# A graph network's tail: x added by VectorE instead of by identity products, ScalarE scaling part of it, and new instruction orders

### What does this kernel compute?

```python
def L0(r, e, A):                       # e and A are both adj
    g = exp(coeff * (e[..., None] - offsets) ** 2)          # 64 offsets
    h = ssp(einsum('bijg,fg->bijf', g, W1) + b1)
    Wf = (einsum('bijf,gf->bijg', h, W2) + b2) * A[..., None]
    rf = einsum('bjd,fd->bjf', r, Wa)
    y = einsum('bjf,bijf->bif', rf, Wf * A[..., None])
    y = ssp(einsum('bif,df->bid', y, Wd1) + bd1)
    return einsum('bid,ed->bie', y, Wd2) + bd2

def L1(x, adj):
    adj = adj + eye
    d = adj.sum(2) ** -0.5                                  # 0 where infinite
    return (d[:, :, None] * adj * d[:, None, :]) @ (x @ weight) + bias

x = layernorm(x + L0(x, adj, adj))
x = layernorm(x + L1(x, adj))
```

### Which lines change?

For the graphs of tails 0 and 1 (`SCALED`, graphs 0 to 5) `residual` multiplies by the centred weight alone, 128 columns. x comes a second time, node-major (`nodes`, 384 KB a core), GpSimd adds a bias row that a new product (`row_product`) makes, and VectorE adds the result to the bank (`whole`). ScalarE writes U and the normalized output of these graphs; VectorE computes only their factors and shifts. Tails 2 and 3 are as before. The orders of all engines, the banks (`STAYS`), `FIRST_SUM`, `LAST_SUM` and the order of stores are new. Two filler products (`idles`) stand in TensorE's opening.

```diff
-STORES = [0, 2, 1, 3]
+STORES = [0, 3, 2, 1]
...
-LAST_SUM = [(3, 1), (4, 1), (5, 0), (5, 1)]
+LAST_SUM = [(3, 0), (4, 0), (5, 0), (5, 1)]
...
+            eng.dma_start(XN[:, :, :].rearrange("p (b a) c -> p b (a c)", a=2), nodes.rearrange("(b p) c -> p b c", p=P)).then_inc(s_nodes, 16)
...
+            def row_product():
...
+                eng.matmul(bank("rowsr")[:, 0:P], BD2X.broadcast_to([P, P]), ident, start=True, stop=True).then_inc(fills("rowsr"), 1)
...
 residual
-                    eng.matmul(bank(stay)[:, bass.ts(j, 2 * P)], XTB[:, g, :], PAIR[:, 2:4, :], start=j == 0, stop=False,
-                               skip_group_check=True)
+                    if t in SCALED:
+                        eng.matmul(twin(t, 2 * b + j)[1], XTB[:, g, :], WGC, start=j == 0, stop=False, skip_group_check=True)
...
 TensorE, the opening
             spread(0)
-            degrees(0)
+            idles("turnd0", 1)
+            turn("direct", 0)
+            idles("E1", 1)
+            spread(1)
             lin1(0)
-            degrees(1)
             project(0)
-            centred()
-            turn("direct", 0)
             project(1)
             starts(0)
-            spread(1)
-            lin2(0, 1)
+            degrees(0)
+            degrees(1)
+            lin1(1)
...
 TensorE, from the last lin1 on (after)
+            lin1(5)
             tail_lin1(0)
+            residual(0, 1)
+            lin2(4, 1)
+            lin2(4, 0)
             residual(0, 0)
+            messages(4, 1, 1)
+            messages(4, 0, 1)
             tail_lin2(0, 0)
             tail_lin2(0, 1)
             tail_lin1(1)
             residual(1, 0)
+            lin2(5, 1)
+            tail_lin2(1, 0)
+            lin2(5, 0)
+            messages(4, 0, 3)
+            messages(0, 1, 3)
+            messages(5, 1, 3)
+            tail_out(0)
+            messages(4, 0, 2)
+            messages(0, 1, 2)
+            tail_lin1(3)
             messages(5, 0, 2)
+            tail_out(1)
+            residual(3, 0)
             tail_lin1(2)
+            tail_lin2(3, 0)
             residual(2, 0)
             tail_lin2(2, 0)
+            tail_out(3)
+            tail_out(2)
             count_bad()
...
 ScalarE
+            def act_support(t):
+                eng.wait_ge(*done(t, "scales"))
+                for b, graphs in enumerate(pairs(t)):
+                    for j, g in enumerate(graphs):
+                        last = eng.activation(U[:, g, :], twin(t, 2 * b + j)[1], ACT.Copy, scale=scales[:, g:g + 1])
+                    last.then_inc(empties(f"R{t}{b}"), 1)
+
+            def act_norm2(t):
+                eng.wait_ge(*done(t, "shifts"))
+                for g in TAIL_GRAPHS[t]:
+                    last = eng.activation(OUT[:, g, :], R2[:, g, :], ACT.Identity, bias=shifts[:, g:g + 1], scale=rstd[1][:, g:g + 1])
+                last.then_inc(act_tail[t], 1)
...
 VectorE
+            def whole(t):
...
+                    last = eng.tensor_tensor(R1[:, mine, :], rows_, XNB[:, mine, :], ALU.add)
...
 VectorE, the end of its order (after)
+            stats_of(3, 1)
             sum2(2)
+            moments_of(3, 1)
             stats_of(2, 1)
+            norm2(1)
             moments_of(2, 1)
+            norm2(3)
+            norm2(2)
             keep_verdict()
...
 GpSimd
+            def node_features(h):
...
+                eng.tensor_tensor(XNB[:, mine, :], XN[:, mine, :], BROW[:, :].unsqueeze(1).broadcast_to([P, mine.stop - mine.start, P]),
+                                  ALU.add).then_inc(s_xnb, 1)
```

More of the change, by code:

```diff
@@ L92 @@
 LISTED = ["match", "value", "edge"]
+SCALED = (0, 1)
 TAIL_DVE = ["stats1", "moments1", "U", "stats2", "moments2", "norm2"]
 TAIL_ACT = ["log", "root1", "rstd1", "root2", "rstd2"]
+SCALED_DVE = ["whole", "stats1", "moments1", "scales", "biased", "stats2", "moments2", "shifts"]
+SCALED_ACT = ["log", "root1", "rstd1", "root2", "rstd2", "norm2"]
+NODES = len([t for t in TAIL_OF if t in SCALED])
 DENSE = 4
@@ L411, in bd_product @@
                 eng.matmul(bank("bdp")[:, 0:P], WD2T, BD1S.broadcast_to([P, P]), start=True, stop=True).then_inc(fills("bdp"), 1)
+            def row_product():
+                wait(eng, *vacant("rowsr"))
+                eng.wait_ge(s_ident, 1)
+                eng.wait_ge(*taken("bdp"))
+                eng.matmul(bank("rowsr")[:, 0:P], BD2X.broadcast_to([P, P]), ident, start=True, stop=True).then_inc(fills("rowsr"), 1)
             def centred():
@@ L517, in tail_out @@
                 eng.wait_ge(s_AI, TAIL_GRAPHS[t][0] // GRAPHS + 1)
-                eng.wait_ge(dve_tail[t], at(TAIL_DVE, 0, "U"))
+                if t in SCALED:
+                    for b in range(len(pairs(t))):
+                        eng.wait_ge(*taken(f"R{t}{b}"))
+                else:
+                    eng.wait_ge(*done(t, "U"))
                 for j, g in enumerate(TAIL_GRAPHS[t]):
@@ L565, in _ @@
[L565 to L570, removed]
+            look_up(0, 1, 0)
+            lin2(0, 1)
+            look_up(0, 0, 0)
+            messages(0, 0, 0)
+            look_up(0, 0, 1)
+            look_up(0, 1, 1)
+            lin1(2)
+            look_up(1, 1, 0)
+            look_up(1, 0, 0)
+            look_up(1, 1, 1)
+            lin2(1, 0)
+            lin2(1, 1)
+            turn("list", 0)
@@ L571, in _ @@
+            centred()
+            look_up(1, 0, 1)
+            bd_product()
+            spread(3)
+            messages(0, 1, 1)
+            messages(1, 0, 0)
+            lin2(2, 0)
+            turn("list", 1)
+            lin1(3)
+            spread(4)
+            row_product()
+            lin2(2, 1)
+            messages(1, 1, 0)
+            spread(5)
+            lin1(4)
+            messages(2, 1, 1)
             messages(2, 0, 0)
+            lin2(3, 1)
             lin2(3, 0)
-            messages(2, 1, 1)
@@ L574, in _ @@
-            lin2(3, 1)
+            folded()
+            messages(3, 1, 0)
             messages(3, 0, 0)
[L576 to L579, removed]
+            lin1(5)
             tail_lin1(0)
+            residual(0, 1)
+            lin2(4, 1)
+            lin2(4, 0)
             residual(0, 0)
-            lin1(4)
-            residual(0, 1)
+            messages(4, 1, 1)
+            messages(4, 0, 1)
             tail_lin2(0, 0)
@@ L762, in _ @@
             eng.preload_act_table_set("natural_log_exp_and_others")
-            negatives(0)
             make_choose()
             squares(0)
+            gauss(0)
+            copy_turned("direct", 0)
             exp_bias()
-            gauss(0)
-            negatives(1)
+            squares(1)
+            gauss(1)
+            exp1(0, 0)
+            exp1(0, 1)
+            copy_features(0)
+            lay_b2(0, 1)
+            log1(0, 0)
+            distance(0, 0)
             copy_degrees(0)
-            exp1(0, 1)
+            copy_features(1)
@@ new lines, in _ @@
+            distance(0, 2)
+            exp1(1, 1)
+            distance(1, 0)
+            distance(0, 3)
+            squares(2)
+            exp1(1, 0)
+            distance(1, 1)
+            copy_listed(0, 1, 0)
+            gauss(2)
+            distance(1, 2)
+            copy_listed(0, 0, 0)
+            copy_listed(0, 0, 1)
+            copy_listed(0, 1, 1)
+            distance(1, 3)
+            log1(1, 0)
+            lay_b2(1, 0)
+            lay_b2(1, 1)
+            log1(1, 1)
+            copy_listed(1, 1, 0)
@@ L818, in _ @@
+            copy_turned("list", 1)
+            negatives(1)
+            exp1(3, 1)
+            squares(4)
+            copy_product("rowsr", BROW[:, :])
+            gauss(4)
             exp1(3, 0)
-            lay_b2(3, 0)
             log1(3, 0)
-            exp1(3, 1)
             lay_b2(3, 1)
             log1(3, 1)
[L824 to L828, removed]
+            lay_b2(3, 0)
             squares(5)
-            log2(0)
@@ L831, in _ @@
             gauss(5)
             exp1(4, 0)
+            copy_product("wp", WDG)
+            exp1(4, 1)
+            log1(4, 0)
             lay_b2(4, 1)
-            log1(4, 0)
+            copy_y(0)
             lay_b2(4, 0)
-            exp1(4, 1)
+            log1(4, 1)
+            exp2(0)
+            log2(0)
             exp1(5, 1)
-            log1(4, 1)
-            scale(0, 0)
             exp1(5, 0)
+            log1(5, 1)
             lay_b2(5, 0)
-            log1(5, 1)
+            lay_b2(5, 1)
@@ L847, in _ @@
             log2(1)
-            scale(0, 1)
+            scale(0, 0)
+            act_support(0)
+            copy_y(3)
+            scale(1, 0)
+            act_support(1)
+            negatives(0)
+            exp2(3)
             copy_y(2)
+            log2(3)
             exp2(2)
             log2(2)
[L852 to L855, removed]
+            scale(0, 1)
+            scale(3, 0)
+            scale(1, 1)
             scale(2, 0)
-            scale(3, 0)
+            act_norm2(0)
+            scale(3, 1)
             scale(2, 1)
```

(179 more changed lines are left out.)

142 lines of the change are left out of this document (41 added, 101 removed), and 16 rows, old and new, of the table STAYS.

### What did one profiled run look like?

One profiled execution on the slowest core, in us unless ns is written; L12 is line 12 of the kernel. 1 busy time (PEld: TensorE's weight loads), 2 busy tenths in 40 slices (PEclk: granted clock), 3 DMA queues, 4 the chain that ended last, 5 costly groups with the idle time before them and its releaser, 6 DMA issues.

```text
span 70.1 us, 1441 instructions; the slowest of 8 cores (68.4 to 70.1 us)
## 1 busy us (share of the span) xinstructions
PE 60.8 (87%) x393; PEld 47.4 (68%) x393; DVE 54.0 (77%) x276; ACT 48.4 (69%) x113; POOL 16.2 (23%) x45
## 2 busy tenths in 40 slices
PE   2939999999999999999999999999999999982000
PEld 1139819885998849794999753858999999641000
DVE  3149999689999999989999970034999975899900
ACT  0727649999999899998980299997982356633600
POOL 6889130780000000000001999500000000020000
PEclk9999999999999999999999999999999999999655
DMA  0959940000000000000000000000000003000040
GB/s 0 185 102 247 278 146 6 0 0 0 0 9 0 0 5 0 0 0 0 9 5 0 0 0 0 0 0 0 0 0 9 0 0 144 6 5 0 17 142 9
DMA packets 2314, 2.32 MB, mean 33 GB/s; under 512 B 248, under 2 KB 1920, under 8 KB 2304
## 3 DMA queue, kind: packets, MB, share of 16 engines
q1 hardware_dynamic: 2144, 2.14, 12.2%
q10 hardware_dynamic: 160, 0.07, 0.3%
HBM read 1.68 MB, written 0.52 MB: 31 GB/s over the span
## 4 chain that ended last, share of the span: by engine, by line
PE 81%; DVE 7%; DMA 5%; issue 1%; ACT 1%
PE bank L463 17%; PE bank L480 16%; PE bank L454 10%; PE bank L403 7%; PE bank L501 5%; DMA diag_rows_sb<-diagonal 5%; PE bank L510 4%; PE bank L390 4%; PE bank L492 3%; PE bank L431 3%; PE bank L373 3%; PE bank L520 2%; DVE R L1098 2%; PE bank L440 1%; DVE OUT L1105 1%
## 5 line engine op out<-in xcount | busy, mean ns | idle before, releaser
L463 PE MATMUL bank<-later_weights,H 128*128 128x128 f32 x96 | 13.0, 282 | 0.0
L463 PEld LDWEIGHTS bank<-later_weights,H 128*128 128x128 f32 x96 | 11.5, 191 | 2.1 <-issue 1.7
L480 PE MATMUL bank<-hot,Z 128*128 128x128 f32 x80 | 10.8, 278 | 0.0
L480 PEld LDWEIGHTS bank<-hot,Z 128*128 128x128 f32 x80 | 9.9, 192 | 0.2
L677 ACT ACTIVATE EX<-bank,first_weights 128x512 f32<-128x512 f32 x12 | 8.2, 689 | 1.5 <-PE bank L454 1.5
L685 ACT ACTIVATE H<-EX,halfc 128x512 f32<-128x512 f32 x12 | 8.6, 722 | 0.0
L1356 POOL TENSOR_SCALAR XTB<-XT,cols 128x512 f32<-128x512 f32 x2 | 3.1, 1578 | 22.8 <-DVE packed_list L911 22.8
L454 PE MATMUL bank<-G,first_weights 64*128 64x512 f32 x24 | 7.7, 724 | 0.0
L1021 DVE TENSOR_SCALAR hot<-OFF,ranks,squareD 128x128 f32<-128x128 f32 x24 | 7.2, 362 | 0.0
L692 ACT ACTIVATE bank<-b_rows 128x512 f32<-128x512 f32 x12 | 7.2, 599 | 0.0
L1038 DVE TENSOR_TENSOR Z<-bank,rows 128x512 f32<-128x512 f32 (+1 forms) x10 | 5.8, 577 | 1.1 <-PE bank L463 1.1
(11 more groups left out here) (153 smaller groups left out, 125.1 us busy)
## 6 DMA issues: line engine op xcount, KB each, us to landing
XT<-x_features SPq DMA_DIRECT2D x2, 256.0 KB, 5.5
A<-adjT SPq DMA_DIRECT2D x2, 128.0 KB, 2.8
A<-adjT SPq DMA_DIRECT2D x1, 256.0 KB, 6.2
out_nodes<-OUT SPq DMA_DIRECT2D x1, 256.0 KB, 2.0
later_weights<-weights SPq DMA_DIRECT2D x1, 192.0 KB, 5.8
later_weights<-w2a SPq DMA_DIRECT2D x1, 128.0 KB, 4.6
out_nodes<-OUT SPq DMA_DIRECT2D x1, 128.0 KB, 1.7
first_weights<-first SPq DMA_DIRECT2D x1, 102.0 KB, 3.9
```

What stands on the lines that cost most here:

```text
L463: last = eng.matmul(bank(stay)[:, bass.ts(p, P)], H[i][:, bass.ts(p, P)], W2T, start=False, stop=p == SLOTS - 1, skip_group_check=True)
L480: last = eng.matmul(bank(stay)[:, bass.ts(g - TAIL_GRAPHS[t][0], P)], Z[u][i][:, p, :], scatter(u, i, p), start=begins, stop=False, skip_g ...
```

### How long did it take before?

| | us |
|---|---|
| median of 3 runs | 71.53 (71.39 to 72.69) |
| profiled execution, its own time | 71.82 |
| its span, slowest core (all cores) | 70.1 (68.4 to 70.1) |
| TensorE busy | 60.8 (87%) |
| VectorE busy | 54.0 (77%) |
| ScalarE busy | 48.4 (69%) |
| GpSimd busy | 16.2 (23%) |

### What did the forecast say?

TensorE was taken to bound the kernel to 61.36 us, then VectorE; 0.3 us gained in the gap-free part, but a later tail put the last store at 66.7 (66.73 before): 71.2 us, range 69.6 to 72.9.

### Did it help?

Change in run time: -0.53%.

| | us |
|---|---|
| after, median of 20 runs | 71.41 (70.69 to 72.49) |
| before, median of 20 runs beside them | 71.79 (71.07 to 72.69) |
| ratio after to before | 0.9947 (95% interval 0.9922 to 0.9973) |
| profiled execution, its own time | 72.05 |
| its span, slowest core (all cores) | 70.3 (66.7 to 70.3) |

The change made the kernel faster by 0.5%, far less than the work that it was to take off TensorE and VectorE.

A forecast was written before the change was run, and what follows sets the result against it.

The forecast's parts named there:

- x by VectorE: TensorE, graphs 0 to 5: a 256-column product becomes one of 128, saving about 0.21 us a graph, 1.3 us in all.
- U and outputs off VectorE: VectorE's tail: U and outputs of six graphs leave, 3.8 us; three wide additions, 1.1 us, and small scalings come.
- a tail that starts later: Moved work of some 4.2 us, less 0.9, delays the second linear layer of graphs 0 to 3, spending VectorE's relief.
- near 51: Forecast end in us of the last product of graphs 0 to 3's second linear layer on TensorE, not 46.67.
- The walk through VectorE's tail: VectorE's new order, added up by the rows' durations from near 51: about 15.6 us to the last store, so 66.7.
- The store behind it: The end of the kernel: 3.4 us of store behind the last store's issue, read from the kernel before.
- the way to a slower kernel: New orders make TensorE wait a few tenths mid-kernel and the late verdict delays a store: 73.3 us, chance of slower 0.20.
- The opening, a loss of 0.8 us: TensorE, at half rate until about 10.5 us, waits for split and copy with degree products put behind: 0.8 us lost.
- TensorE without a gap: TensorE bounds the kernel where the change acts, running without a gap from 4.72 to 61.36 us.

### Why was the prediction right in its number and where its steps failed?

The forecast was no change beyond 2%, 71.2 us, with 69.6 to 72.9 as range. The kernel took 71.41 us, 0.9947 of the kernel before (0.9922 to 0.9973).

**The main cause of the small result is that the new orders lose at both ends what the new arithmetic gains, and of the two the opening sets the time.** In the profiled executions, slowest core against slowest core, the changed kernel gains 3.1 us between the end of the second `lin1` and ScalarE's store, and loses 1.9 in the opening and 1.4 behind that store. With the old arithmetic in the new orders the kernel took 75.33 us, 3.6 more than before, and it lay in the same two places (1.9 and 2.0). No run mends both ends at once.

In the opening the new order makes TensorE wait for the first split and puts useful products behind, and on most cores it then works at half rate for longer. In the profiled execution five cores of eight ran their first `lin1` at half rate, where one had. With five more filler products, two at the start and three in the waits, the changed kernel took 70.03 us, 0.973 of the kernel before (0.9672 to 0.9789), and no core was at half rate in its first `lin1`; two more fillers at the start of the kernel before changed nothing (1.0039, 0.9986 to 1.0093). With the degree products of four graphs back in the wait it took 70.46 us. Without the two fillers that stand in the waits the gain was gone (1.0001, 0.9953 to 1.0049). The median core did gain 1.3 to 1.4 us (67.5 after; 68.8 and 68.95 in two sets of runs before); the slowest, which is the time, 0.6 at most (69.5 after; 69.5 and 70.1 before). That more work for TensorE in the opening brings the full rate sooner is shown; how much of it has to stand where, and why one core gets the full rate and another does not, stays open. One rival for a part of the opening's loss is untested: every kernel with the new orders also fetches x a second time there (384 KB), so that from 8.8 to 10.5 us the transfers run at 294 GB/s where they ran at 146. On the profiled cores of the changed kernel three waited for the diagonal, where two had, and one waited 0.44 us for x, where none had.

**x by VectorE, 0.21 us a graph off TensorE: right.** Two graphs' product went from 0.86 to 0.45 us. The working behind it divides less well: 1.92 us for four graphs less 0.89 for as many narrow instructions is 0.26 a graph and 1.5 us in all. The 0.21 comes out where one of the two terms, 1.06, is replaced by the 0.86 of its like.

**U and outputs off VectorE, 3.8 us for 1.1 of additions: right, and worth more than the forecast let it be.** With this arithmetic undone in the new orders the kernel took 75.33 us, 3.9 more. The forecast said that this relief is spent on a tail that starts later. It is in part: the last product of graphs 0 to 3's second linear layer ended at 51.06 us on the slowest core, for which "near 51" had been worked out. That this came out is luck in part. The same sum (46.67 before, 4.2 of work ahead of it, 0.9 of narrower products less, 0.2 of row product, 0.8 lost in the opening) with the measured loss of 1.9 gives 52.1. From the second `lin1` to this point TensorE took 33.72 us, for 29.03 before, 1.0 less than the moved work adds up to. No run separates what saved it; in part it is `lin2`, whose 96 instructions took 12.3 us where they took 13.0.

**The walk through VectorE's tail, 15.6 us to the last store: 1.1 too long.** It took 14.5 (51.06 to 65.57). A likely reason, argued and not tested, is that the walk laid instructions end to end that overlap a little in the rows (one begins at 63.13 and takes 0.28, the next begins at 63.33), which adds up over a chain of this length. VectorE was busy for 13.65 of the 14.40 us from 51.10 to 65.50, so to walk along it was sound.

**The store behind it, 3.4 us: too short, and this hid the miss before.** The verdict is now VectorE's last result, and from ScalarE's store to the end it took 4.7 us on the slowest core. With the verdict read some 2.6 us further ahead of that store this became 3.1 to 3.3 us on six cores of eight, while the time itself stayed the same within its interval (0.9946 of the kernel before, 0.9892 to 0.9999). The forecast had named the late verdict only as part of the way to a slower kernel. 51 + 15.6 + 3.4 and 51.06 + 14.5 + 4.7 both give about 70: two terms were off by 1.1 and 1.3 us in opposite directions, which is luck. Nor does the 71.2 of the forecast follow from these steps: they put the last store at 66.7 us, where the kernel before had it (66.73), and so give no gain at all.

**The opening, a loss of 0.8 us: the mis-sized term.** It took half rate until 10.5 us as a fixed time, from the one core that the page before shows. That core was the exception: the other seven ran `lin1` at the full rate, from 6.5 to 8.3 us on. Nor is the time fixed, as it hangs on whether TensorE is kept busy: in the changed kernel three cores have the full rate by 9 us and two only at about 13 and 14 (worked out from how long their projections took). Measured on the slowest core, the second `lin1` ends at 17.34 us, against 17.64 before, but before there were 2.0 us of `lin2` and 0.2 of weight products done by then: a loss of about 1.9 us. On the median core the same sum (15.1, against 16.3 less 2.2) gives 1.0, near the 0.8.

**TensorE without a gap: true of the core shown alone.** Six of the other seven cores of the kernel before wait 0.2 to 2.1 us in all between their first spread and their second `lin1`.

The Trainium skill's page "TensorE: Matmul & The Clock Gate", section "Part 1: The HAM clock gate", says that the array runs at 1.2 GHz when it has been idle and at 2.4 GHz once it has been busy, and that the number of slow products varies from run to run. The traces agree with both: the same products took 1.16 or 2.22 us on different cores of one execution, and where the rate fell again after a rise the granted clock reads 0.50, the level of 1.2 GHz. Ahead of the first rise the profile's clock column reads 1.00 even while products take twice their time. The page also holds that "the ramp penalty is <1% of a typical kernel span"; here two kernels that differ in five filler products lie about 2% apart (0.973 and 0.9947), so for this kernel of 70 us on eight cores the measurement decides otherwise.

### What carries over to other kernels?

When a program runs on eight cores and its time is that of the slowest, compare the opening of all cores before sizing a change: one core's chain can be the exception. An order that makes TensorE wait in its first ten microseconds can cost the wait and, afterwards, products at half rate, as it did here on five cores of eight. Fill the wait with products that are needed anyway, or with empty ones, and look at the duration of the same product on each core to see whether it worked. When a change brings new arithmetic and new orders together, run the new orders with the old arithmetic: here that showed the orders to cost 3.6 us and the arithmetic to be worth 3.9. A result that the engines' last branch and a store wait for belongs well ahead of the last output.

### What did the runs show of the hardware that was not expected?

The half rate of the start does not show in the granted clock, and a later fall does. Two stretches in which TensorE is busy throughout, mostly with the same projections, first core 0 of the changed kernel, then core 0 of the kernel without the two fillers in the waits (us, busy time of PE, PEld, DVE, ACT, POOL, then PEclk, DMA share, GB/s):

```profile
10.50:14.00 3.50, 3.50 (x17) 3.50 (x17) 2.10 (x16) 2.66 (x5) 0.00 (x0) 1.00 0.11 40
```

```profile
8.40:11.80 3.40, 3.40 (x18) 3.40 (x18) 3.35 (x23) 3.29 (x6) 1.82 (x3) 0.54 0.64 207
```

The sixteen projections took 3.78 us in the first and 3.48 in the second, where 2.05 is the full rate. In the first the rate had not risen yet, and the clock column reads 1.00, the level of 2.4 GHz. In the second it had: the turn took 0.22 us and `lin1` 1.16. TensorE had stood idle for 0.70 and 0.77 us ahead of that `lin1`; behind it, from 9 to 12 us, the clock reads 0.50, the level of 1.2 GHz. Four of the eight cores of that execution (0, 2, 4 and 5) show such a fall. So the half rate is the lower clock where the profile can show it; ahead of the first rise only the duration of the same product on different cores tells, 2.22 against 1.16 us for `lin1`.

VectorE got slower next to GpSimd. Four `hot` instructions of VectorE, first while GpSimd stood idle, then while it worked, and GpSimd's rows of that time (core 0 of the changed kernel):

```profile
27.36 1.11 DVE L1069 TENSOR_SCALAR hot<-OFF,ranks,squareD 128x128 f32<-128x128 f32 x4
...
35.75 2.35 DVE L1069 TENSOR_SCALAR hot<-OFF,ranks,squareD 128x128 f32<-128x128 f32 x4
```

```profile
34.95 1.32 POOL L1427 TENSOR_TENSOR AI<-A,pair 128x512 f32<-128x512 f32 x1
36.24 1.26 POOL L1442 TENSOR_TENSOR XNB<-XN,BROW 128x512 f32<-128x512 f32 x1
```

The new orders put more of them beside GpSimd's work, some of which is new: the 40 `hot` instructions took 13.7 us where they took 12.2. VectorE's U and output instructions fell by 3.7 us, but with these 1.5 and 2.0 of new additions, scales and shifts it was busy for 54.5 us, for 54.0 before. It lies where TensorE runs without a gap, so no loss of time is seen from it.
